# First stage of a window-attention and expert kernel: the sort's instructions are spread over other slots of an image

## The chip, the cores and the metric

The kernel runs on one core of a Trainium2 chip. The time is the device time of one execution in microseconds (us). Three executions before the change took 7872.43 to 7874.43 us, with a median of 7873.46 us. A further execution was recorded by the hardware profiler; it took 7884.25 us.

The core has engines that each work through a queue of their own, in order: TensorE (PE, matrix products; its weight loads are listed as PEld), VectorE (DVE), ScalarE (ACT), GpSimd (POOL) and SyncE (SP, which here issues transfers). They wait for each other by semaphores.

## The reference, cut to what matters

The input is 32 images of 32 x 32 tokens with 128 features. Two parts follow each other.

- Window attention. The features are normalised, the image is cut into 8 x 8 windows, and each window attends to itself (8 heads of 16 features). Then the image is rolled by 4 rows and columns and a second, masked attention of the same weights follows. The result is added to the input.
- A graph step with experts. 524288 random edges (and one loop for each of the 32768 tokens) carry messages of 16 values between tokens, with a softmax over the edges that arrive at a token:

```
e = leaky_relu(a_src[src] + a_dst[dst]);  e_max = segment_max(e, dst)
ee = exp(e - e_max[dst]);                 denom = segment_sum(ee, dst)
agg = segment_sum(h[src] * ee / denom[dst], dst) + b_gat
```

From `agg` come scores for 4 experts; the best two are weighted and their two-layer networks are added to the token. To form the sums over `dst`, the kernel sorts the 557056 edges by destination.

## The kernel before, in words

The program has three stages, one after the other, with a barrier between them: `attention` (the first some 1980 us), `edges` and `combine`. `edges` starts when all that `attention` stores has landed, the sorted keys among it.

The first stage does two things at once, and they share VectorE.

**Attention in steps and slots.** Step n (from -2 to 36) works on image n in its first attention (stream A) and on image n-2 in its second one (stream B). Steps 2 to 31 have both streams. A step has 8 slots (`PAIRS`), and every engine's queue is written out slot after slot. In slot j:

- TensorE writes the scores of a pair of windows for both streams (L892, and masks at L897) after a wait for `s_sub`, which VectorE raises when it has read the scores of the slot before (there is one bank of scores). Then it turns the exponentials of two slots before (L911) and weighs the values of three slots before (L926); in odd slots the latter waits for `s_nrm`, which VectorE raises once it has divided the outputs of the pair before (`normalised_output`, L1111 and L1114). Then come the tasks of the slot (`SLOT_TASKS`): projections to queries, keys and values (L807, L819), the attended outputs (L828), results (L838 to L843), turned tiles (L852), graph features (L861). Each writes one of two banks in turn, and waits until ScalarE has emptied it.
- VectorE takes the maximum of the scores (L1125) and subtracts it (L1127), which raises `s_sub`. It then does the sort's instructions that the slot has been given. In even slots `normalised_output` stands behind the first half of these (`sorts // 2`). In slot 4 the statistics of an input image follow (L1024 on `attn_xin`), in slot 7 those of a result (L1024 on `attn_x`).
- ScalarE takes the exponential of the slot before, copies the turned exponentials, and empties the banks.
- GpSimd works out the scale of each token from the statistics; ScalarE applies it.

**The sort.** A bitonic sort of 4096 columns on 128 partitions is 754 VectorE instructions (minima at L1035, maxima at L1040; most of them on 128 x 1024 elements). Where the order of the sort crosses partitions, TensorE turns blocks of keys (tasks with names in S, L874), ScalarE writes them back (L710). There are 38 such turns, in 146 pieces.

**Who decides in which slot the sort's instructions stand.** `place_sort` walks the sort's steps and keeps a credit in microseconds. On entering a slot it adds `spare(slot)`; as long as the credit is above zero it places an instruction there, and takes 0.16 + 0.00104 us per element from the credit (1.225 us for 1024 columns). A turn puts its pieces into the next slots, at most two in each, and the instructions that read them stand in a later slot. `spare` is 7.8 us less an estimate of what VectorE does in the slot otherwise. Only the estimates by slot, in the dictionary or tuple below, are touched by the change. The order of the 754 instructions, their sizes and their waits stay.

Of the kernel before, what the change touches and what calls it, by code (L numbers as in the profile page):

```python
# [255 lines left out]
def attention(nc, x, w_qkv, b_qkv, w_o, b_o, w_gat, att_src, att_dst, edge_index, x2_out, tnT_out, node_rows, sorted_keys):  # L256
# [8 lines left out]
    with ExitStack() as ctx:  # L265
# [111 lines left out]
        def spare(slot):  # L377
            k, j = divmod(slot, PAIRS)
            n = k + FIRST_STEP
            if n < 0:  # L380
                return 3.0 if n == -1 and j > 0 else 0.0
            two = LAG["B"] <= n < IMAGES
            busy = (2.5 if two else 1.5) + 0.8
            busy += {4: 3.6, 7: 3.0}.get(j, 0.0)
            return SLOT_US - (0.0 if two else 1.5) - busy

        def mask_of(j, e):

            below, right = j // 2 == WGRID - 1, j % 2 == 1 and e == 1
            return {(False, False): None, (False, True): 0, (True, False): 1, (True, True): 2}[(below, right)]  # L390

        turns, turn_tasks, transfers, sort_operations = place_sort(spare, PAIRS)

        def active(what, n):
# [1583 lines left out]
```

## Time and profile before

| | us |
|---|---|
| median of 3 executions | 7873.46 (7872.43 to 7874.43) |
| profiled execution | 7884.25, span 7882.7 |
| first stage, to the first instruction of the second | about 1980 |
| DVE busy in the span | 4962.2 (63%), 6509 instructions |
| POOL busy | 4886.4 (62%) |
| PE busy | 3944.5 (50%) |
| ACT busy | 2084.2 (26%) |

In the profile's view of 40 equal slices of the span, the first ten, which are the first stage, show VectorE at 8 or 9 tenths busy and more, TensorE at 8 or 9 tenths in most. In the rows below, "idle before" is the time that the engine stood still ahead of an instruction, and the arrow names what ended it.

### The profile page before, as it was taken

What the parts mean: (1) busy time and instruction counts of PE and PEld (TensorE: products, weight loads), DVE (VectorE), ACT (ScalarE), POOL (GpSimd) and SP (SyncE); (2) the same over time, 40 slices, a digit from 0 to 9 for tenths busy, and PEclk for the clock granted to TensorE, in tenths of its full rate; (3) what the DMA queues carried; (4) which work ended last, traced back from release to release, by engine and by line L of the source; (5) the groups of instructions that cost most, each with busy time, mean ns of one, the idle gap of its engine ahead of it and who ended that gap; (6) DMA issues with size and microseconds to landing.
All of it is one profiled execution on the core that took longest, in us unless ns stands there. A gap on an engine that the chain in (4) does not pass through costs nothing. (4 is left out here: it accounts for less than half of the span.)

```text
span 7882.7 us, 90264 instructions
## 1 busy us (share of the span) xinstructions
PE 3944.5 (50%) x32089; PEld 2512.1 (32%) x32216; DVE 4962.2 (63%) x6509; ACT 2084.2 (26%) x4059; POOL 4886.4 (62%) x5602
## 2 busy tenths in 40 slices
PE   5889999987343343334334334334333433433347
PEld 3666666665222122122222212212212222221123
DVE  9999999988455455455455445545545545544568
ACT  4777777775111111111111111111111111111100
POOL 4222222212777777777777777777777777777674
PEclk8999999998666666666666666666666666666578
DMA  1222222211111111111111111111111111111189
GB/s 51 56 60 59 54 60 61 63 51 57 46 44 33 33 39 38 33 37 39 33 33 44 33 33 44 33 33 39 38 33 38 38 33 33 44 33 33 33 251 276
DMA packets 503673, 417.68 MB, mean 53 GB/s; under 512 B 160547, under 2 KB 400339, under 8 KB 502867
## 3 DMA queue, kind: packets, MB, share of 16 engines
q1 hardware_dynamic: 355842, 356.89, 14.4%
q0 software_dynamic: 147552, 56.96, 6.3%
q8 instruction: 190, 3.11, 0.2%
q14 instruction: 89, 0.72, 0.0%
HBM read 203.44 MB, written 176.45 MB: 48 GB/s over the span
## 5 line engine op out<-in xcount | busy, mean ns | idle before, releaser
L1622 POOL DMA_INDIRECT edge_G<-node_rows,edge_src x4352 | 4141.1, 952 | 1326.3 <-issue 1326.3
L1677 PE MATMUL edge_hbank<-edge_xt,edge_w 128*128 128x512 f32 x1024 | 703.2, 841 | 2782.1 <-ACT edge_hid L1647 2768.0
L1426 DVE TENSOR_TENSOR edge_oh<-edge_wbank,edge_dlf 128x3072 bf16<-128x3072 f32 x512 | 1681.8, 3350 | 47.1 <-PE edge_cbank L1702 32.1
L1383 DVE COPY edge_O<-edge_O 128x24 f32<-128x24 f32 x64 | 11.6, 181 | 2373.5 <-DMA edge_G<-node_rows,edge_src 2373.5
L1677 PEld LDWEIGHTS edge_hbank<-edge_xt,edge_w 128*128 128x128 f32 x1024 | 248.0, 270 | 3201.6 <-ACT edge_hid L1647 3056.3
L1702 PE MATMUL edge_cbank<-edge_oh 128*128 128x256 bf16 x4096 | 815.3, 369 | 640.6 <-DVE edge_oh L1426 639.9
L1657 ACT ACTIVATE edge_w<-edge_w 128x272 f32<-128x272 f32 x64 | 27.5, 429 | 4074.1 <-DVE edge_w L1397 4074.1
L569 POOL TENSOR_TENSOR attn_nw<-attn_st 128x8 f32<-128x8 f32 x64 | 42.4, 662 | 1413.2 <-DVE attn_st L1024 1413.2
L1702 PEld LDWEIGHTS edge_cbank<-edge_oh 128*128 128x128 bf16 x4096 | 479.4, 126 | 952.7 <-DVE edge_oh L1426 812.8
L1035 DVE TENSOR_TENSOR attn_keys<-attn_keys 128x1024 f32<-128x1024 f32 (+1 forms) x340 | 477.2, 1403 | 8.7 <-DVE attn_keys L1040 0.5
L1040 DVE TENSOR_TENSOR attn_keys<-attn_keys 128x1024 f32<-128x1024 f32 (+1 forms) x340 | 476.0, 1400 | 0.1
L1691 PE MATMUL edge_ybank<-edge_w,edge_hid 128*128 128x128 f32 x4096 | 474.3, 277 | 0.0
L1691 PEld LDWEIGHTS edge_ybank<-edge_w,edge_hid 128*128 128x128 f32 x4096 | 462.1, 192 | 26.1 <-ACT edge_hid L1647 26.1
L1647 ACT ACTIVATE edge_hid<-edge_hbank,edge_b1c 128x512 f32<-128x512 f32 x512 | 345.2, 687 | 238.7 <-PE edge_hbank L1677 237.9
L1125 DVE TENSOR_REDUCE attn_mx<-attn_score 128x16 f32<-128x1024 f32 (+1 forms) x272 | 314.3, 1156 | 88.6 <-PE attn_score L892 51.1
L892 PE MATMUL attn_score<-attn_km,attn_qT 64*64 64x256 f32 x4096 | 292.5, 399 | 85.9 <-DVE attn_S L1127 78.1
L1127 DVE TENSOR_TENSOR attn_S<-attn_score,attn_mx 128x1024 f32<-128x1024 f32 (+1 forms) x272 | 316.0, 1162 | 9.3
L1819 PE MATMUL comb_total<-comb_ye,comb_ident 128*128 128x512 f32 x512 | 240.8, 634 | 159.9 <-DVE comb_ye L1913 81.4
L926 PE MATMUL attn_out<-attn_vx,attn_pT 128*64 128x34 f32 x8192 | 298.0, 228 | 13.8 <-DVE attn_att L1114 13.8
L758 ACT ACTIVATE attn_pT<-attn_turn 128x1024 f32<-128x1024 f32 (+1 forms) x272 | 268.1, 986 | 128.8 <-PE attn_turn L911 127.1
L911 PE MATMUL attn_turn<-attn_ident,attn_S 128*128 128x128 f32 x2048 | 292.7, 286 | 0.8 <-ACT attn_pT L758 0.8
L1836 POOL DMA_INDIRECT comb_srow<-state_rows,end_index x256 | 241.9, 945 | 78.1 <-issue 78.1
(281 smaller groups left out, 6378.9 us busy)
## 6 DMA issues: line engine op xcount, KB each, us to landing
edge_G<-node_rows,edge_src POOLq DMA_INDIRECT x4352, 2.3
expert_out<-edge_yo SPq DMA_DIRECT2D x64, 1024.0 KB, 4.3
comb_ye<-expert_out SPq DMA_DIRECT2D x32, 2048.0 KB, 13.7
state_rows<-edge_O SPq DMA_DIRECT2D x64, 816.0 KB
attn_km<-attn_kT SPq DMA_DIRECT2D x1024, 32.0 KB, 2.0
attn_xin<-in_x SPq DMA_DIRECT2D x32, 512.0 KB, 4.3
attn_xres<-in_x SPq DMA_DIRECT2D x32, 512.0 KB, 5.3
x_rows<-attn_x SPq DMA_DIRECT2D x32, 512.0 KB, 3.3
```

The costliest lines, as they stand in the source:

```text
L911: last = pe.transpose(turn_bank[:, st, g * P:(g + 1) * P], src, ident[:, :])
L926: last = pe.matmul(out_bank[e * WTOK:(e + 1) * WTOK, j % OUT_SLOTS, c:c + VW], pT[j % 2][:, st, g, e * WTOK:(e + 1) * WTOK], vx[st][:, 2 * ...
L1035: return dve.tensor_tensor(out, a, b, ALU.min)
L1040: return dve.tensor_tensor(out, a, b, ALU.max)
L1125: dve.tensor_reduce(top, scores, AX_X, ALU.max).then_inc(s_mx, 1)
L1127: dve.tensor_tensor(S[j % RING_S][:, :, lo:hi, :, :].rearrange("p a s h k -> p a (s h) k"), scores, top.unsqueeze(3).to_broadcast([P, 2, ( ...
L1426: dve.tensor_tensor(oh[:, r:r + WIDE, :, :].rearrange("p t k n -> p (t k) n"), iota.unsqueeze(1).to_broadcast([P, 3 * WIDE, P]), dlf[:, t: ...
L1622: pool.indirect_dma_start(G[b][:, t, :], None, node_rows, bass.IndirectOffsetOnAxis(ap=src[b][:, t:t + 1], axis=0)).then_inc(s_g[b][2 * t ...
L1647: act.activation(hid[:, k, :], hbank[k % 2][:, :], ACT.Gelu, bias=b1c[:, k:k + 1]).then_inc(s_ge, 1)
L1677: pe.matmul(hbank[k % 2][:, :], w1[:, k // HB, (k % HB) * P:(k % HB + 1) * P], xt[b][:, :], start=True, stop=True).then_inc(s_l1, 1)
L1691: last = pe.matmul(ybank[:, t, x * P:(x + 1) * P], hid[:, x * HB + h, t * P:(t + 1) * P], w2[:, x, h, :], start=False, stop=(x == EXPERTS ...
L1702: pe.matmul(cbank[:, 0:HI], oh[:, t % RING, 0, :], oh[:, t % RING, 1:3, :].rearrange("p k n -> p (k n)"), start=(t == 0), stop=(t == HC - ...
```

## The change

One line of `spare` changes. Before, the estimate of VectorE's other work grew by 3.6 us in slot 4 and by 3.0 us in slot 7. After, it has a number for each slot; the eight numbers have the same sum, 6.6 us.

```diff
             two = LAG["B"] <= n < IMAGES
             busy = (2.5 if two else 1.5) + 0.8
-            busy += {4: 3.6, 7: 3.0}.get(j, 0.0)
+            busy += (0.7, 0.7, 0.7, 0.7, 3.6, -0.6, -0.9, 1.7)[j]
             return SLOT_US - (0.0 if two else 1.5) - busy
```

`place_sort` then places the same instructions with other credits: fewer in slots 0 to 3 of a step, more in slots 5 to 7.

## Rows read from the trace of the kernel before

**Rows 1.** Busy times in two stretches; columns name engines, instructions, granted clock, DMA.
```profile
585.40:1551.10 965.70, 879.53 (x11899) 629.43 (x11933) 911.72 (x1086) 759.83 (x1746) 229.67 (x504) 1.00 0.22 59
1551.10:1613.90 62.80, 54.85 (x691) 39.95 (x694) 46.72 (x57) 43.32 (x98) 15.28 (x39) 0.92 0.21 59
```

**Rows 2.** Waits, steps 10 to 26: waiter <- releaser, total us, times, longest us.
```profile
DVE attn_mx L1125 <- PE attn_score L892: 33.7, 19, 3.2
...
DVE attn_mx L1125 <- PE attn_score L897: 9.8, 11, 3.9
...
PE attn_score L892 <- DVE attn_S L1127: 6.2, 10, 1.1
```

**Rows 3.** Timeline of DVE, step 20 and its end: start, duration, instruction [idle before].
```profile
1159.52 1.23 DVE L1125 TENSOR_REDUCE attn_mx<-attn_score 128x16 f32<-128x1024 f32 x1 [2.60 <-PE attn_score L892]
...
1212.26 1.64 DVE L1024 BATCH_NORM_STATS2 attn_st<-attn_x 128x6 f32<-128x128 f32 x8
1215.15 1.23 DVE L1125 TENSOR_REDUCE attn_mx<-attn_score 128x16 f32<-128x1024 f32 x1 [1.26 <-PE attn_score L892]
```

**Rows 4.** Timeline of PE, slots 4 and 5 of step 20.
```profile
1183.95 1.09 PE L892 MATMUL attn_score<-attn_km,attn_qT 64*64 64x256 f32 x16 [1.08 <-DVE attn_S L1127]
...
1191.23 1.09 PE L892 MATMUL attn_score<-attn_km,attn_qT 64*64 64x256 f32 x16 [0.76 <-DVE attn_S L1127]
...
1194.45 1.97 PE L861 MATMUL attn_misc<-attn_wgat,attn_tnT 128*128 128x24 f32 x16
...
1197.33 1.05 PE L843 MATMUL attn_misc<-attn_wo,attn_attB 128*128 128x128 f32 x8
```

**Rows 5.** Instructions by line and shape, first stage: count, busy us, mean ns, idle before.
```profile
L1035 DVE TENSOR_TENSOR attn_keys<-attn_keys 128x1024 f32<-128x1024 f32 x282 | 344.5, 1222 | 8.0 <-DVE attn_keys L1040 0.5
```

**Rows 6.** Waits, steps 3 to 9.
```profile
PE attn_score L892 <- DVE attn_S L1127: 25.1, 19, 2.4
...
PE attn_out L926 <- DVE attn_att L1114: 6.5, 11, 1.0
...
DVE attn_mx L1125 <- PE attn_score L892: 5.2, 2, 2.8
```

**Rows 7.** Timeline of DVE, first slot of step 8.
```profile
474.48 1.22 DVE L1125 TENSOR_REDUCE attn_mx<-attn_score 128x16 f32<-128x1024 f32 x1 [2.32 <-PE attn_score L892]
```

**Rows 8.** Waits, step 27.
```profile
DVE attn_mx L1125 <- PE attn_score L897: 11.1, 2, 6.1
...
DVE attn_mx L1125 <- PE attn_score L892: 5.1, 2, 4.4
...
PE attn_score L892 <- DVE attn_S L1127: 4.4, 3, 3.2
```

**Rows 9.** Timeline of PE, slot 5 of step 27 and its end.
```profile
1583.83 1.09 PE L892 MATMUL attn_score<-attn_km,attn_qT 64*64 64x256 f32 x16 [3.16 <-DVE attn_S L1127]
...
1588.49 3.61 PE L861 MATMUL attn_misc<-attn_wgat,attn_tnT 128*128 128x24 f32 x16
...
1595.71 1.09 PE L892 MATMUL attn_score<-attn_km,attn_qT 64*64 64x256 f32 x16
```

**Rows 10.** Waits, steps 28 to 30.
```profile
PE attn_score L892 <- DVE attn_S L1127: 7.9, 5, 2.1
DVE attn_mx L1125 <- PE attn_score L892: 7.8, 3, 4.4
```

**Rows 11.** Waits, steps 32 and 33.
```profile
DVE attn_mx L1125 <- PE attn_score L897: 14.6, 4, 6.5
```

**Rows 12.** Timeline of all engines, end of the first stage.
```profile
1957.43 1.64 DVE L1024 BATCH_NORM_STATS2 attn_st<-attn_x 128x6 f32<-128x128 f32 x8
...
1967.51 3.18 ACT L715 ACTIVATE attn_normed<-attn_x,attn_nw 128x128 f32<-128x128 f32 x8 [10.37 <-POOL attn_nw L583]
...
1980.28 0.19 POOL L1595 IOTA edge_posi<- 128x68 int32 x1 [12.81 <-POOLq L265]
```

**Rows 13.** The costliest group of the page (second stage): busy, mean ns, idle before.
```profile
L1622 POOL DMA_INDIRECT edge_G<-node_rows,edge_src x4352 | 4141.1, 952 | 1326.3 <-issue 1326.3
```

## The prediction, written before the changed kernel ran

> **What bounds the kernel now.** I read the table of busy times by stretch first, then the waits of the first stage, then the timelines of single steps, and last the end of the stage and the costliest group of the page.
>
> The change touches the first stage only. In its long middle, steps 10 to 26, VectorE is busy for 911.7 of 965.7 us and TensorE for 879.5 [rows 1]. Two engines that are both nearly full are two chains, tied together once in every slot: TensorE may not write the next scores before VectorE has read the last ones, and VectorE can't start a slot before its scores are there. So a step lasts as long as VectorE's work plus its waits for scores, and equally as long as TensorE's work (its waits for ScalarE counted in) plus its waits for VectorE. The waits show both: VectorE waits 33.7 + 9.8 = 43.5 us for scores, TensorE 6.2 us for VectorE [rows 2]. The first of VectorE's waits, 2.8 us, lies ahead of step 10 and is the longest of the stretch before as well [rows 6]; so 40.7 us belong to these 17 steps. Taken away from 965.7 us, the waits leave 925.0 us of VectorE (54.4 a step) and 959.5 us of TensorE with ScalarE (56.4 a step).
>
> Step 20 shows how the two waits come about in one step. From one first slot to the next it lasts 1215.15 - 1159.52 = 55.63 us. VectorE ends its last work of the step, the statistics, at 1212.26 + 1.64 = 1213.90 and then stands still for 1.26 us until the scores come [rows 3]. Yet earlier in the same step, in slots 4 and 5, TensorE stood still for 1.08 and 0.76 us since VectorE was late [rows 4]. VectorE is late in the middle of a step and early at its end. A wait of TensorE that is followed by a wait of VectorE is time that nobody uses, and only that can be won: where one chain never waits, it sets the time whatever the order of the other.
>
> **What the change moves.** The work is the same: 754 sort instructions, of which the 128 x 1024 ones last 1.222 us [rows 5]. No wait is added, no transfer, and the queues of SP and POOL keep their order. I worked the planner's sums from the code. A step with two streams has slot credits of 4.5 us, but 0.9 in slot 4 and 1.5 in slot 7: 29.4 in all, or 24 instructions at 1.225. After, it is 3.8 in slots 0 to 3, 0.9, 5.1, 5.4 and 2.8, again 29.4. The steady pattern goes from 4 4 3 4 1 4 3 1 to 3 3 3 3 1 4 5 2. So three instructions a step, 3 x 1.22 = 3.7 us of VectorE, leave slots 0, 1 and 3; two go to slot 6 and one to slot 7. Slot 5 keeps four in spite of its larger credit.
>
> **What that is worth, stretch by stretch.** VectorE reaches slot 4 of a step 3.7 us earlier, and slot 7's end when it did before.
>
> *Steps 10 to 26.* TensorE's own chain, 959.5 us, is the longer one, so 6.2 us is all that TensorE can win by not waiting. In a step like 20, 1.08 and 0.76 are both under 3.7, so they go; VectorE then finds its scores ready, its 1.26 us go with them, and the step becomes VectorE's 55.63 - 1.26 = 54.4 us. In steps with more turned pieces TensorE never waits for VectorE; there VectorE's wait just moves from slot 7 to slots 1 to 4, at no gain. I take 5 of the 6.2.
>
> *Step 27.* VectorE waits 16.2 us and TensorE 4.4 [rows 8]; the 4.4 us at the end of VectorE's sum are the wait at the start of step 28. The sort runs out of instructions in this step, after two long ones that cross the halves, and the long wait of TensorE, 3.16 us, stands ahead of slot 5. In the slot behind it TensorE runs at 1.2 GHz: the same 16 products take 3.61 us, against 1.97 in step 20, and the slot lasts 1595.71 - 1583.83 = 11.88 us [rows 9], against 1197.33 + 1.05 - 1191.23 = 7.15 there, ahead of that step's turned pieces [rows 4]. With three instructions fewer by the end of slot 3 the wait is 3.16 - 3.7, so none. That gives back up to 4.4 us of waits and 11.88 - 7.15 = 4.7 us of half clock. The waits of slots 6 and 7 stay, since no instructions of the sort are left there. I take 8 of the 9.1.
>
> *Steps 28 to 30.* TensorE waits 7.9 us, VectorE 7.8 [rows 10]. The longest of the latter, 4.4 us, is the same wait at the start of step 28, which the change can't fill. What remains is 3.4; I take 3.4 of it, rounded to 3.
>
> *Steps 3 to 9.* VectorE waits only 5.2 us here, in two places, TensorE 25.1 [rows 6]: VectorE is the longer chain, and 5.2 is all there is. One of the two, 2.32 us [rows 7], is the start of step 8; the planner now puts one more instruction in front of it. The other is the 2.8 us ahead of step 10. I take 3 for both.
>
> *Steps 32 and 33.* VectorE waits 14.6 us, in the main two waits that end at the start of slot 6 behind a long slot 5 [rows 11]. Slot 5 has one instruction more in each: 2 x 1.22 = 2.4.
>
> *The end.* The last statistics (1957.43) are followed by GpSimd, then ScalarE at 1967.51, and the second stage begins at 1980.28 [rows 12]. As many sort instructions stand in that step as before, 33, and its statistics come as much earlier as VectorE does. The second stage is led by GpSimd's 4352 gathers, 4141 us and 1326 us between them [rows 13], and nothing of it is touched: what the first stage gains goes through in full.
>
> Sum: 5 + 8 + 3 + 3 + 2.4 = 21.4, say 22 us. Against its own time, the profiled execution of 7884.25 us would become 7862. The median of the runs is 10.8 us under the profiled one; I take the same 22 us from it: 7851.5 us. Forecast by this mechanism alone: 7840 to 7860.
>
> **Bounds of what isn't in the trace.** The gain can't exceed what both chains could give: 6.2 + 9.1 + 3.4 + 5.2 + 14.6 = 38.5; of the last only two instructions' worth of each long wait, 2 x 2 x 1.22 = 4.9, can be reached, hence 29, and 34 if a wait of ScalarE goes with each. From below, the steps' new pattern could gain nothing but the extra instructions that fall into VectorE's waits in slot 5 of the last steps, 2.4.
>
> **Rivals.**
>
> *A. TensorE is the bound, waits only change place.* For it: TensorE's chain is the longer in steps 10 to 26, and when its waits for VectorE go, those for ScalarE may grow in their place (slot 4 has ScalarE behind the heaviest slot, 3). Against it: in steps 20, 27 and 28 to 30 waits of both signs stand side by side. It would leave, say, 3 of step 27's waits and 2.4 of the end: 5 us, 7868. Chance 0.14.
>
> *B. The clock.* TensorE's clock falls after waits, and the falls may come in other places. A fall costs what the start of step 8 shows, 2.32 us [rows 7]. VectorE stays the bound in steps 3 to 9, so TensorE goes on waiting some 25 us there, now in slots 1 and 5. If each of the seven steps had a fall, 7 x 2.32 = 16 us would be lost and 22 - 16 = 6 left: 7867. Against it: with the same amount of waiting before, the trace shows one such loss in these steps. The Trainium skill (TensorE: Matmul & The Clock Gate, HAM oscillation) speaks for this rival: it says that waits between bursts of matmuls drop the engine to its low rate, each time again. By that rule, step 27's loss is explained and its removal expected as well; the trace agrees with the row of 3.61 against 1.97. Chance 0.07.
>
> *C. Slower: slot 6 holds back slot 7.* With five instructions in slot 6, two stand ahead of `normalised_output` instead of one. TensorE's weighing in slot 7, and behind it the attended outputs, which go back and forth with ScalarE, wait for that. The trace shows such a wait in steps 3 to 9, where slots hold longer instructions: 6.5 us in 11 cases [rows 6]. The price is one instruction, 1.22 us, a step; it decides where TensorE, not VectorE, is the later engine at the end of slot 7. In the 20 steps with five instructions in slot 6 (10 to 26, 28 to 30) that is 24.4 us, and the gains of steps 10 to 26 and 28 to 30, 8 us, would not come: 22 - 8 - 24 = -10, so 7884. Against it: where TensorE is late, its weighing comes after the division anyway. Chance 0.05.
>
> **Chances.** The forecast has 0.74. What can be told from no change here is 0.2%, 15.7 us: faster than 7857.7 us. Of the forecast's 0.74, 0.69 lies below that and 0.05 above. A and B are within it, C half within (0.02) and half slower (0.03). Faster 0.69, same 0.28, slower 0.03. The range for 8 in 10 goes from 34 us down to 4.5 us down: 7839 to 7869.
>
> **What would show it.** Right: in the changed trace TensorE's waits for VectorE in steps 10 to 31 are nearly gone; VectorE's wait behind the last statistics of a step is gone, with shorter ones in slots 1 to 4; the 16 products of slot 5 in step 27 take 2.0 us; VectorE's waits in the rows above fall by some 20 us in sum. Wrong: steps 10 to 26 keep their 965 us and the half clock stays in step 27 (A); L861 or the scores last twice as long in some of steps 3 to 9 (B); TensorE waits for L1114 in slot 7, about 1 us a step, with VectorE idle right behind (C). A second stage of another length would mean that the time came from elsewhere.

## The result and the profile after

The changed kernel takes 7837.84 us (median of 6 runs, 7832.34 to 7839.3), against 7873.34 us of the kernel before on the same chip (6 runs, 7872.43 to 7881.24). The ratio is 0.9953 [0.9943, 0.9964] (in brackets, here and below, the 95% interval): 35.5 us faster. The forecast was 7851.5 us, 22 us faster, in a range from 7839 to 7869; the measured time lies 1.2 us below that range. The direction was right and so were most of the places; the size was too small.

Two executions of the kernel before and three of the kernel after were recorded (the second and third come from the experiments `before2`, `again` and `after2`). A step begins with its first maximum (L1125) on VectorE; the table gives the length of stretches of steps in us, worked out from these starts. "32 to 33, slot 6" ends with slot 6 of step 33, and the next column goes on from there.

| | start of step 0 | 0 to 2 | 3 to 9 | 10 to 26 | 27 | 28 to 30 | 31 | 32 to 33, slot 6 | to the second stage | first stage |
|---|---|---|---|---|---|---|---|---|---|---|
| before, 1st | 67.3 | 132.2 | 385.8 | 965.8 | 62.75 | 169.6 | 53.7 | 90.4 | 52.7 | 1980.3 |
| before, 2nd | 64.6 | 132.2 | 384.8 | 963.8 | 57.92 | 177.4 | 53.7 | 86.6 | 54.7 | 1975.7 |
| after, 1st | 63.5 | 129.1 | 382.8 | 958.0 | 53.21 | 165.5 | 55.1 | 81.3 | 52.2 | 1940.6 |
| after, 2nd | 63.7 | 129.1 | 382.2 | 957.6 | 53.21 | 165.4 | 55.1 | 85.9 | 51.3 | 1943.6 |
| after, 3rd | 67.8 | 129.2 | 382.1 | 959.1 | 53.21 | 165.5 | 55.1 | 77.8 | 52.1 | 1941.8 |
| means, after less before | -1.0 | -3.1 | -2.9 | -6.6 | -7.1 | -8.0 | +1.4 | -6.8 | -1.8 | -36.0 |

The last line's terms add up to -35.9, close to the 35.5 of the medians. So the gain lies in the first stage, spread over nearly all of its steps. The second stage, from its first instruction (L1595) to the first one of the last stage (L1836), took 5510.9 us in the first trace of before, but 5498.7 in the second, and 5502.3, 5499.9 and 5496.8 after. Its 4352 gathers took 4141.1 us in the first trace of before [rows 13], but 4128.9 in the second and 4127.0 to 4132.8 after: the first trace was long by chance. The page of the kernel after:

```profile
L1622 POOL DMA_INDIRECT edge_G<-node_rows,edge_src x4352 | 4132.8, 950 | 1325.9 <-issue 1325.9
```

The profiled execution after, 7837.61 us, against the rows of before. Busy times of steps 10 to 26 and of step 27 (columns as in [rows 1]):

```profile
575.40:1533.40 958.00, 883.23 (x11958) 630.68 (x11959) 911.80 (x1088) 759.45 (x1747) 240.19 (x504) 1.00 0.22 60
1533.40:1586.60 53.20, 48.97 (x675) 34.68 (x672) 45.29 (x57) 42.16 (x97) 18.50 (x42) 1.00 0.23 63
```

VectorE's 911.8 us are the same work as before; only the time around it is shorter. In step 27 the granted clock is 1.00 throughout, where [rows 1] have 0.92.

Waits of steps 10 to 26 (waiter <- releaser, total us, times, longest us):

```profile
DVE attn_mx L1125 <- PE attn_score L897: 22.4, 19, 3.9
DVE attn_mx L1125 <- PE attn_score L892: 13.6, 12, 2.5
```

VectorE's waits fall from 43.5 [rows 2] to 36.0 us, 7.5 less. A row for PE's matmuls (L892) waiting for `attn_S` no longer exists in this stretch: the 6.2 us are gone, as are the waits inside and at the end of step 20. End of that step on VectorE (start, duration, instruction):

```profile
1198.64 1.23 DVE L1035 TENSOR_TENSOR attn_keys<-attn_keys 128x1024 f32<-128x1024 f32 x1
1199.78 1.64 DVE L1024 BATCH_NORM_STATS2 attn_st<-attn_x 128x6 f32<-128x128 f32 x8
1201.33 1.21 DVE L1125 TENSOR_REDUCE attn_mx<-attn_score 128x16 f32<-128x1024 f32 x1
```

No idle time is noted behind the statistics, where [rows 3] have 1.26. And slots 4 and 5 on PE:

```profile
1170.97 1.09 PE L892 MATMUL attn_score<-attn_km,attn_qT 64*64 64x256 f32 x16
...
1175.99 1.09 PE L892 MATMUL attn_score<-attn_km,attn_qT 64*64 64x256 f32 x16
```

Neither has the 1.08 and 0.76 of [rows 4]. The step lasts 1201.33 - 1147.25 = 54.08 us, forecast 54.4, before 55.63.

Step 27, slot 5 on PE and the start of slot 6:

```profile
1561.31 1.09 PE L892 MATMUL attn_score<-attn_km,attn_qT 64*64 64x256 f32 x16 [0.85 <-DVE attn_S L1127]
...
1564.53 1.97 PE L861 MATMUL attn_misc<-attn_wgat,attn_tnT 128*128 128x24 f32 x16
...
1568.39 1.09 PE L892 MATMUL attn_score<-attn_km,attn_qT 64*64 64x256 f32 x16
```

The products take 1.97 us, not 3.61 [rows 9]. The wait ahead of this slot 5 is 0.85 us, not 3.16; forecast was none. Waits of steps 28 to 30:

```profile
DVE attn_mx L1125 <- PE attn_score L892: 4.4, 1, 4.4
PE attn_score L892 <- DVE attn_S L1127: 2.3, 3, 0.9
DVE attn_mx L1125 <- PE attn_score L897: 0.3, 1, 0.3
```

Of VectorE's waits only the 4.4 at the start of step 28 and 0.3 stay, TensorE's fall from 7.9 [rows 10] to 2.3. Steps 3 to 9, in a window that ends just ahead of step 10:

```profile
PE attn_score L892 <- DVE attn_S L1127: 20.3, 20, 2.4
...
PE attn_out L926 <- DVE attn_att L1114: 6.3, 9, 1.0
...
DVE attn_mx L1125 <- PE attn_score L897: 0.4, 1, 0.4
```

The 5.2 us of [rows 6] hold VectorE's wait of 2.8 at the start of step 10, which this window leaves out; it is 1.4 us now. So VectorE waits 1.8 instead of 5.2 us: the 2.32 of [rows 7] are gone, the other wait is halved. The waits behind the division (L1114) are no more than before. Steps 32 and 33:

```profile
PE attn_score L892 <- DVE attn_S L1127: 9.7, 8, 2.3
DVE attn_mx L1125 <- PE attn_score L897: 7.2, 4, 5.2
```

VectorE's 14.6 [rows 11] are halved. TensorE's waits for VectorE are not fewer here: 9.7 us, where the first trace of before has 6.5. The end of the stage:

```profile
1918.40 1.64 DVE L1024 BATCH_NORM_STATS2 attn_st<-attn_x 128x6 f32<-128x128 f32 x8
...
1926.71 3.18 ACT L715 ACTIVATE attn_normed<-attn_x,attn_nw 128x128 f32<-128x128 f32 x8 [11.52 <-POOL attn_nw L583]
...
1940.64 0.19 POOL L1595 IOTA edge_posi<- 128x68 int32 x1 [13.97 <-POOLq L265]
```

From the statistics to the second stage it is 22.2 us, before 22.9 [rows 12].

### The profile page after: what moved, and what is told of

Its sections match the earlier page's. It is cut to its first block and busy times, and to the rows that moved or that the text cites. A ratio compares the mean times of both kernels' runs of the same rounds, so it can differ in the third digit from the quotient of the medians.

```text
span 7836.1 us, 90391 instructions
## 1 busy us (share of the span) xinstructions
PE 3945.1 (50%) x32216; PEld 2503.7 (32%) x32216; DVE 4957.5 (63%) x6509; ACT 2081.4 (27%) x4059; POOL 4888.6 (62%) x5602
## 5 line engine op out<-in xcount | busy, mean ns | idle before, releaser
L1622 POOL DMA_INDIRECT edge_G<-node_rows,edge_src x4352 | 4132.8, 950 | 1325.9 <-issue 1325.9
L1426 DVE TENSOR_TENSOR edge_oh<-edge_wbank,edge_dlf 128x3072 bf16<-128x3072 f32 x512 | 1682.3, 3349 | 52.1 <-PE edge_cbank L1702 36.8
L1125 DVE TENSOR_REDUCE attn_mx<-attn_score 128x16 f32<-128x1024 f32 (+1 forms) x272 | 313.8, 1154 | 55.3 <-PE attn_score L897 34.1
L892 PE MATMUL attn_score<-attn_km,attn_qT 64*64 64x256 f32 x4096 | 290.7, 397 | 70.8 <-DVE attn_S L1127 61.2
L926 PE MATMUL attn_out<-attn_vx,attn_pT 128*64 128x34 f32 x8192 | 296.5, 227 | 13.5 <-DVE attn_att L1114 13.4
L1836 POOL DMA_INDIRECT comb_srow<-state_rows,end_index x256 | 242.4, 947 | 78.1 <-issue 78.1
```

The costliest lines, as they stand in the source:

```text
L1125: dve.tensor_reduce(top, scores, AX_X, ALU.max).then_inc(s_mx, 1)
L1426: dve.tensor_tensor(oh[:, r:r + WIDE, :, :].rearrange("p t k n -> p (t k) n"), iota.unsqueeze(1).to_broadcast([P, 3 * WIDE, P]), dlf[:, t: ...
L1622: pool.indirect_dma_start(G[b][:, t, :], None, node_rows, bass.IndirectOffsetOnAxis(ap=src[b][:, t:t + 1], axis=0)).then_inc(s_g[b][2 * t ...
L1836: pool.indirect_dma_start(srow[k % 2][:, t, :], None, state_rows, bass.IndirectOffsetOnAxis(ap=ix[:, at:at + 1], axis=0)).then_inc(s_rows[ ...
```

## The experiments

Except where said, a run was timed beside the kernel before on the same chip in five rounds. `again` and the three parts shared one set of runs (before 7868.46 us), `warm`, `slot7`, `slot6` and `reverse` a second (7870.93), the last three a third (7869.96).

**The change again, and in three parts.** The edit with a condition on the step: none, steps 10 to 26, 27 and later, under 10.

```diff
-            busy += {4: 3.6, 7: 3.0}.get(j, 0.0)
+            busy += (0.7, 0.7, 0.7, 0.7, 3.6, -0.6, -0.9, 1.7)[j] if 10 <= n <= 26 else {4: 3.6, 7: 3.0}.get(j, 0.0)
```

> The changed kernel unaltered, to see what of the differences between the two traces comes back. Theory (waits of both engines that faced each other are gone): 33 to 38 us under before, and its trace again has step 27 near 53.2 us, steps 10 to 26 near 958, steps 32 and 33 without half clock in slot 5 of step 33. Rival (part of the 39 us of the first stage is chance of one execution): the 3.8 us that step 0 began earlier, and the clock of step 33, come out otherwise, and the time with them by 4 to 9 us.

> The new numbers in steps 10 to 26 alone, the old ones elsewhere. Theory: TensorE's waits for VectorE in these steps, 6.2 us, go, and the 17 steps take 957 to 960 us instead of 965.7; the time is 6 to 9 us under before. Rival (the gain is the clock of steps 27 and 33): the time stays within 3 us of before.

> The new numbers from step 27 on, the old ones before it. Theory: step 27 takes 53 to 54 us instead of 62.8, steps 28 to 30 165 to 166 instead of 169.6, steps 32 and 33 some 9 us less; the time is 18 to 23 us under before, the greater part of the gain from a tenth of the steps. Rival (waits that face each other everywhere alike): 6 to 10 us under before, in proportion to the number of steps.

> The new numbers up to step 9, the old ones after it. Theory: VectorE's waits there, 2.3 us in steps 0 to 2 and 5.1 around steps 8 and 10, go: 4 to 7 us under before, and the three parts (early, mid, late) add up to the whole, 35 us. Rival (the clock falls more often in steps 3 to 9, where VectorE is the longer chain): within 3 us of before.

| | median us | ratio | us less |
|---|---|---|---|
| again | 7835.08 | 0.9958 [0.9944, 0.9972] | 33.4 |
| mid, steps 10 to 26 | 7862.24 | 0.9992 [0.9983, 1.0002] | 6.2 |
| late, 27 and later | 7849.0 | 0.9975 [0.9965, 0.9985] | 19.5 |
| early, under 10 | 7861.94 | 0.9991 [0.9982, 1.0001] | 6.5 |

The parts add up to 32.2 of 33.4 us; that they depend on each other is not seen, but intervals of some 8 us to either side leave room for it. More than half comes from step 27 on. Mid and early are each too small to be told from nothing by their intervals alone; their traces give them a place. Steps 10 to 26 last 959.6 us in mid (963.8 and 965.8 in the two traces of before). In early, steps 0 to 2 last 129.1 and steps 3 to 9 382.1, as in the whole change. What was expected of steps 32 and 33 did not come: in again and in late, slot 5 of both is at the low clock, and the two steps last 85.9 us in each, instead of losing some 9 us in late.

**How many instructions must move.** In steps 10 to 26, slot7 moves one per step from slot 3 to 7, slot6 two from slots 0 and 1 to 6, and reverse two the other way, from slots 5 and 6 to slot 2, which then has five. In the steps before, where slots hold fewer instructions, slot6 and reverse move one or two. Each run has one of the three added lines; the names behind # are not part of them.

```diff
-            busy += {4: 3.6, 7: 3.0}.get(j, 0.0)
+            busy += (0.0, 0.0, 0.0, 1.2, 3.6, 0.0, 0.0, 1.8)[j]    # slot7
+            busy += (1.0, 1.0, 0.3, -0.1, 3.6, 0.0, -2.2, 3.0)[j]  # slot6
+            busy += (-1.0, -0.6, -0.6, -1.0, 3.6, 0.9, 1.6, 3.7)[j] # reverse
```

> One instruction a step is moved, from slot 3 to slot 7 (4 4 3 3 1 4 3 2 in the steady pattern); slots 5 and 6 keep what they had. Theory (what counts is how much earlier VectorE reaches slots 4 and 5, and how much it has left to do behind them; one of three instructions): a third to a half of the gain, 10 to 18 us under before. Rival (VectorE's wait stands at the end of slot 7, and an instruction there fills it): nearly all, 28 us or more.

> Two instructions a step are moved, from slots 0 and 1 to slot 6 (3 3 3 4 1 4 5 1 in the steady pattern); slot 7 keeps one. Theory: two thirds of the gain or somewhat more, 20 to 28 us under before. Rival (the wait at the end of slot 7 has to be filled there): at most 8 us under before, with VectorE's waits ahead of slot 0 as they were.

> The opposite: instructions go from slots 5 and 6 to slots 0 to 3 (4 4 5 4 1 3 2 1 in the steady pattern, before it was 4 4 3 4 1 4 3 1). Theory: VectorE comes later still to slots 4 and 5, TensorE waits for it there, and VectorE waits for TensorE at the end of the step: 25 to 45 us over before, with waits of both engines grown by about the same amount. Rival (steps 10 to 26 are TensorE's, whatever VectorE's order): within 8 us of before.

- slot7: 7846.1 us, 0.9972 [0.996, 0.9983], 24.8 less: between the theory's number and the rival's, so the theory's size was missed. TensorE's waits in steps 10 to 26 fall only to 2.8 us (6.5 in the second trace of before) and the stretch to 962.4; step 27 falls to 55.64, steps 28 to 30 to 165.8.
- slot6: 7852.03 us, 0.9978 [0.9969, 0.9987], 18.9 less, a little under the theory's number. Steps 10 to 26: 962.0, step 27: 54.42, steps 28 to 30: 165.3.
- reverse: 7926.98 us, 1.007 [1.0057, 1.0084], 56 more; more than the theory said.

One instruction is enough for most of what is won in steps 27 to 30. In the first ten steps the two runs part: steps 0 to 2 and 3 to 9 last 130.1 and 383.2 us in slot7, but 132.6 and 388.2 in slot6, no less than before (132.2; 385.8 and 384.8). There it is the instruction in slot 7 that counts, as the rival of slot7 said. And in slot6 only 0.2 us are left of TensorE's waits for VectorE in steps 10 to 26, but its waits for ScalarE add up to 78.1 us, against 75.4 and 74.9 before and 74.2 after, and the stretch wins 2.8 us in place of 6.6: part of the waits changed place, as rival A has it.

Reverse shows what instructions in the first slots cost. Waits of steps 3 to 9 in it:

```profile
PE attn_score L892 <- DVE attn_S L1127: 37.5, 23, 4.0
...
DVE attn_mx L1125 <- PE attn_score L897: 26.4, 10, 5.1
...
DVE attn_mx L1125 <- PE attn_score L892: 13.7, 6, 3.0
```

Both engines wait more, TensorE 37.5 and VectorE 40.1 us, against 25.1 and 5.2 [rows 6] (2.3 without the wait at the start of step 10, which the window of reverse leaves out too), and these steps last 425.3 us instead of 385. Slot 5 of step 8 on PE shows how it grows so much:

```profile
534.27 1.99 PE L892 MATMUL attn_score<-attn_km,attn_qT 64*64 64x256 f32 x16 [4.03 <-DVE attn_S L1127]
...
540.16 3.61 PE L861 MATMUL attn_misc<-attn_wgat,attn_tnT 128*128 128x24 f32 x16
...
547.47 1.09 PE L892 MATMUL attn_score<-attn_km,attn_qT 64*64 64x256 f32 x16
```

TensorE waits 4.03 us for VectorE, comes out of the wait at 1.2 GHz (16 score products take 1.99 us instead of 1.09), and needs 547.47 - 534.27 = 13.2 us for the slot. VectorE then waits 5.1 us for the next scores. So a good part of the loss is the clock behind the waits. Windows of steps 3 to 9 in reverse and in the first trace of before (columns as in [rows 1]):

```profile
205.40:630.70 425.30, 361.47 (x4695) 257.55 (x4709) 378.62 (x376) 286.87 (x650) 87.26 (x207) 0.92 0.20 53
199.50:585.40 385.90, 335.78 (x4688) 238.72 (x4703) 377.33 (x376) 284.19 (x643) 98.63 (x205) 0.99 0.22 59
```

For the same products TensorE is busy 25.7 us longer, at a granted clock of 0.92 instead of 0.99.

**The clock alone.** warm leaves the sort where it was, and keeps TensorE at work by repeating scores with the same values: twice in slot 4 of steps 27 to 30, three times in slots 2 to 4 of steps 32 and 33.

```diff
+                        for _ in range(3 if n >= IMAGES and j in (2, 3, 4) else 2 if 27 <= n <= 30 and j == 4 else 1):
```

> The kernel before, with the old numbers of the planner; TensorE writes the same scores more than once where it waits for VectorE: twice in slot 4 of steps 27 to 30, three times in slots 2 to 4 of steps 32 and 33. Nothing else moves. Theory (beside the waits, half clock behind TensorE's idle time is a term of its own, of 4 to 5 us for each fall into a busy slot 5): slot 5 of steps 27 to 30, 32 and 33 runs at full clock, steps 32 and 33 take 80 to 82 us instead of 90.4, step 27 58 instead of 62.8 where it fell; time 7 to 12 us under before. Rival (the slots last long for another reason, and the low clock is only where they are): the slots keep their length or grow by the added products, time same or up to 5 us over.

It took 7862.06 us, 0.9989 [0.998, 0.9998], 8.9 less than before. In its trace steps 27 to 30 last 229.0 us (before 232.4 and 235.3), and steps 32 and 33 85.6 (90.4 and 86.6); slot 5 of step 33 was still at the low clock, and the scores of slot 5 of step 27 too (1.98 us), so part of what was expected was missed: 80 to 82 us for steps 32 and 33, 58 for step 27, which took 59.5. So the half clock that warm took away cost the kernel before some 8 us, with an interval from 1.6 to 15.7. That the rest of these steps' gain comes from the order of the sort is inferred, not measured by itself.

**Other executions of both kernels.** Both are unchanged; the kernel before ran once, under the profiler, the kernel after was timed.

> The kernel before, unchanged, in a second profiled execution, to tell what of the differences between the two traces belongs to the change. Theory: the fall of TensorE's clock in step 27 and the longer second stage of the first trace (5510.9 us) are of that execution alone; the second stage comes at 5498 to 5502 us, step 27 at 58 to 60 us instead of 62.75, steps 32 and 33 (to slot 7) at 86 to 90, and the first stage ends at 1973 to 1980 us. Rival: they belong to this order of the sort; then step 27 is 62 to 63 us again with the half clock in its slot 5, and the second stage 5510. The start of step 0 is 67.4 us in all traces with this order of the first steps but one (62.5 with one instruction moved), so it is 67.4 if the program decides it, and either 63 or 67 if the execution does.

> The kernel after, unchanged, for a third profiled execution and as the neighbour of the next run. Ratio 0.9950 to 0.9960. If the program decides the start, step 0 starts at 63.5 to 63.7 us a third time; if the execution does, it may be 67.4. Step 27 is 53.2 us, steps 10 to 26 957 to 958 us.

before2 took 7868.82 us; after2 7835.42 us, 0.9957 [0.9943, 0.9971], with 959.1 us for steps 10 to 26, a little over what was expected. Step 27 of before2 lasts 57.92 us, so the fall in it was of the first execution alone. But this execution has falls in slots 4 and 5 of steps 28, 29 and 30 instead, and these last 177.4 us. Windows of step 27 and of steps 28 to 30 (columns as in [rows 1]), first the kernel before:

```profile
1545.40:1603.30 57.90, 50.14 (x691) 35.89 (x693) 46.69 (x57) 43.20 (x98) 15.23 (x39) 1.00 0.23 64
1603.30:1780.70 177.40, 158.38 (x2071) 114.02 (x2077) 162.78 (x185) 129.45 (x292) 26.38 (x68) 0.95 0.20 52
```

then the kernel after:

```profile
1538.10:1591.30 53.20, 48.75 (x673) 34.65 (x672) 45.33 (x56) 42.09 (x97) 17.84 (x42) 1.00 0.23 63
1591.30:1756.80 165.50, 152.28 (x2102) 109.33 (x2110) 162.62 (x186) 130.08 (x293) 27.83 (x64) 1.00 0.22 58
```

VectorE's work is the same 162.7 us; the granted clock is 0.95 in the one and 1.00 in the other. Slot 5 of step 29 on PE, before:

```profile
1694.73 1.09 PE L892 MATMUL attn_score<-attn_km,attn_qT 64*64 64x256 f32 x16 [1.82 <-DVE attn_S L1127]
...
1699.46 3.61 PE L861 MATMUL attn_misc<-attn_wgat,attn_tnT 128*128 128x24 f32 x16
...
1706.63 1.09 PE L892 MATMUL attn_score<-attn_km,attn_qT 64*64 64x256 f32 x16
```

and after:

```profile
1677.86 1.09 PE L892 MATMUL attn_score<-attn_km,attn_qT 64*64 64x256 f32 x16 [0.86 <-DVE attn_S L1127]
...
1681.07 1.97 PE L861 MATMUL attn_misc<-attn_wgat,attn_tnT 128*128 128x24 f32 x16
...
1684.93 1.09 PE L892 MATMUL attn_score<-attn_km,attn_qT 64*64 64x256 f32 x16
```

The wait ahead is 1.82 us in the one and 0.86 in the other; the slots last 11.9 and 7.07 us. In the first trace of before the same step had the same wait and no fall:

```profile
1703.82 1.09 PE L892 MATMUL attn_score<-attn_km,attn_qT 64*64 64x256 f32 x16 [1.81 <-DVE attn_S L1127]
1707.03 1.97 PE L861 MATMUL attn_misc<-attn_wgat,attn_tnT 128*128 128x24 f32 x16
```

That is the pattern: with the old order some slot of steps 27 to 30 is at the low clock in both traces of before (and in those of mid, early and warm, where these steps have the old order or, in mid, that from step 27 on), but not always the same one. With the new order none is, in the three traces of after and those of late and dup_after.

**On top of the change.** dup_after is the kernel after with the scores of slots 2 to 4 of steps 32 and 33 computed three times, with the same values.

```diff
+                        for _ in range(3 if n >= IMAGES and j in (2, 3, 4) else 1):
```

> The kernel after, with the scores of slots 2 to 4 of steps 32 and 33 computed three times each (same values), so that TensorE does not stand idle ahead of the long slot 5. Theory (the half clock in slot 5 of these steps costs about 4 us each time it falls, and it falls in one or both of the steps): 2 to 6 us below the kernel after, ratio to the kernel before 0.9945 to 0.9955. Rival (the idle time ahead of it is not what sets the clock, or the added products delay the slots as much): the same as the kernel after or up to 3 us above it.

7832.95 us (7823.96 to 7836.99), 0.9955 [0.9942, 0.9969]: 2.5 us below after2 beside it. The spreads overlap, so that this is faster is not shown. In the profiled execution, 7823.96 us, the granted clock of steps 32 and 33 is 1.00 and they last 76.6 us:

```profile
1806.10:1882.70 76.60, 66.86 (x901) 47.57 (x903) 72.93 (x101) 48.79 (x109) 14.86 (x30) 1.00 0.20 55
```

The three traces of after have one low slot 5 in these steps, two, and none, so what remains to be won there is itself a matter of chance.

## Why the prediction was right in kind and too small

*What failed.* Three terms of the sum were too small: steps 0 to 2, put at nothing without a reason, gave 3.1 us; the half clock was counted in step 27 alone, and steps 27 to 30 gave 15.1 instead of 11; steps 32 and 33 gave 6.8 instead of 2.4. With them the cap of 29 us failed, and so did the end of the range at 34, whose last 5 us (waits for ScalarE) had no row behind them. That the time fell just outside the range is within the spread: again and after2 gained 33.4 and 34.5 us. That 22 us were some 12 too few is not.

*The mechanism.* In steps 10 to 30, a wait of TensorE for VectorE, followed by a wait of VectorE for TensorE, is what was won; in the steps before, where VectorE is the longer chain, it is VectorE's waits. Step 20 does what was said, to 0.3 us; reverse loses by the same mechanism and by the clock behind the waits.

*Steps 10 to 26*, 5 forecast: 6.2 timed (mid), 6.6 in the means. All of TensorE's waits went, not five sixths of them. The statement that TensorE's own waits are the limit held: they were 6.2 and 6.5 us, and its waits for ScalarE did not grow (75.4 and 74.9 before, 73.8 to 74.2 after). In slot6 they did.

*Steps 3 to 9*, 3 forecast: 2.9, from the two waits that were named. How near it came is partly luck: the wait at the start of step 8 was 2.32 us in the one trace of before, behind a fall of the clock, and 1.43 in the other.

*Steps 27 to 30*, 8 + 3 forecast: 7.1 + 8.0. I put the half clock into the account where the one trace had it, 4.7 us in step 27, and counted only 3.4 us of waits for steps 28 to 30. The second trace shows that these steps have the same waits of some 2 us ahead of slot 5 and lose the clock in another execution. Without any fall the old order would last 57.92 + 58.18 + 57.00 + 54.42 = 227.5 us (the steps without a fall, from either trace), the new one lasts 218.7: 8.8 us of waits, near the 7.4 that I had counted (4.4 and 3). The falls add 4.9 us in the one trace and 7.8 in the other, 6.3 in the mean, where the 8 of step 27 left 3.6 for them.

*Steps 32 and 33*, 2.4 forecast: 6.8 in the means. I counted VectorE's longer slot 5 alone, and that came as forecast: where the clock did not fall, VectorE's wait behind slot 5 is 2.2 us before and 0.9 to 1.0 after, some 2.4 for the two steps. No term held the low clock, nor what the other slots win. A low slot 5 lasts 11.3 to 11.9 us here, from one maximum of VectorE to the next, another 7.1. Without low ones, the old order would last 90.4 - 4.3 - 4.3 = 81.8 or 86.6 - 4.8 = 81.8 us, the new one 77.1 to 77.8: 4 to 4.7 us won by the order. The other 2 to 3 us are a difference in chance falls between two and three executions, and not shown to be the change's: with mid and early, which end with the old order, and late, which has the new one, there are 1.5 low slots 5 a trace with the old order and 1.25 with the new. TensorE's waits for VectorE grew in these steps, so here the mechanism of the two waits is not what was won.

*Steps 0 to 2*, nothing forecast: 3.1, the same in every trace, early's too. They have VectorE's wait for scores as well, with TensorE's waits in the same steps. From the first trace of before, up to step 3:

```profile
PE attn_score L892 <- DVE attn_S L1127: 26.8, 16, 4.0
...
DVE attn_mx L1125 <- PE attn_score L892: 2.3, 2, 1.2
```

After, VectorE has no such row there, which makes 2.3 of the 3.1 us; the rest was not traced. I had read the stretches from step 3 on only. This is the plainest omission.

*Step 31*, nothing forecast: 1.4 us longer, since its slot 6 has five instructions of the sort where it had three and lasts 9.2 us instead of 7.5. Step 35 has two fewer in turn.

*The end*, 0 forecast: 1.8 less in the means, but the five traces (51.3 to 54.7 us) overlap too nearly to say more.

So the sum, 21.4, lacks 3.1 for steps 0 to 2, some 4 in steps 27 to 30 (2.7 of it the clock, 1.4 waits), some 4 in steps 32 and 33, and 1.6 in steps 10 to 26. The cap of 29 us failed for the same reason: it left out steps 0 to 2, and beside the 4.7 us of half clock in step 27 it was made from waits alone. A wait that costs the clock gives back more than itself.

*The rivals.* A is out for this change: waits of both signs fell, 958 us instead of 965; slot6 shows that it was a real danger. B is out as a loss: in steps 3 to 9 the granted clock is 0.97 to 0.99 after the change and 0.99 before, and they last 382.1 to 382.8 us whichever it is, since VectorE is the longer chain there. Reverse, at 0.92, shows the loss that B meant. B's price of 2.32 us for a fall was too high for the place it was taken from: the wait at the start of step 8 is 1.43 us in the second trace of before, where the clock did not fall ahead of it, so the fall cost 0.9. The clock did move the result, on the other side: the change took away the waits behind which it fell. The Trainium skill (TensorE: Matmul & The Clock Gate, HAM oscillation) says that gaps between bursts drop the rate each time again; I used it for the rival and for step 27, and did not ask which other slots have such gaps. The traces agree with it in kind, but the gap of 1.8 us in step 29 had a fall in one of the two executions of the kernel before. C is out: in steps 10 to 26 after, no matmul of L926 waits for L1114 (only its weight loads, 0.5 us in all, before 1.3), and in steps 3 to 9 it is 6.3 against 6.5 us.

## What to carry to other kernels

Where two engines hand a single buffer back and forth, look for a wait of one followed by a wait of the other: it is recoverable by moving work behind the first wait, by as little as one instruction, as long as no wait for a third engine takes its place. Price such a wait on TensorE with the low clock that may follow it, in every slot that has a wait of that size, not only in the one that fell in the execution at hand. A second recorded execution of the unchanged kernel tells what is chance; here it would have shown that the low clock changes its place.

## What the runs showed of the hardware that was not expected

The start of step 0, 63.5 to 67.8 us, has nothing to do with the change: both kernels have values near 64 and near 67. It goes with a chain of 15 tiny GpSimd instructions (128x8, some 0.2 us each) beside VectorE's building of the keys. In the first trace of before (POOL and DVE by start):

```profile
20.10 0.20 POOL L571 TENSOR_TENSOR attn_nw<-attn_st 128x8 f32<-128x8 f32 x1
20.40 4.34 POOL L572 TENSOR_SCALAR attn_nw<-attn_nw 128x8 f32<-128x8 f32 x1
...
34.64 7.75 POOL L579 TENSOR_TENSOR attn_nw<-attn_nw 128x8 f32<-128x8 f32 x1
...
45.99 1.06 POOL L583 TENSOR_TENSOR attn_nw<-attn_nw 128x8 f32<-128x8 f32 x1
```

```profile
20.25 4.42 DVE L1003 TENSOR_TENSOR attn_keys<-attn_keys 128x4096 int32<-128x4096 int32 x1 [0.64 <-DMA attn_keys<-in_L_ffn_edge_index]
...
34.61 2.01 DVE L1036 SCALAR_TENSOR_TENSOR attn_keys<-attn_keys 128x1024 f32<-128x1024 f32 x1
...
42.35 1.23 DVE L1036 SCALAR_TENSOR_TENSOR attn_keys<-attn_keys 128x1024 f32<-128x1024 f32 x1
```

Beside VectorE's L1003 a GpSimd instruction of 0.2 us took 4.34 us, and another one 7.75 us, the length of four of VectorE's, which themselves took 2.01 instead of 1.23 us while it lasted. Which of the 15 are caught differs with the time at which a transfer lands and lets L1003 start. In the first trace of after L1003 starts at 20.93, L574 and the last one, L583, are caught, and the chain ends at 43.0 instead of 47.05. In the five traces of the table step 0 starts 20.3 to 20.5 us behind that end, wherever it lies. No run was made for this alone. The Trainium skill (SBUF — State Buffer, Who interferes with whom) has VectorE instructions with two inputs in SBUF contend with GpSimd's reads, the later one blocked fully. The stretched GpSimd instructions agree with that; that VectorE's are stretched as well, without being blocked, is more than it says.
